# A decoder kernel on one core: sixteen batches in one pass of each loop instead of two passes of eight

## The edit

`G` becomes 16, so each loop is one pass over sixteen batches, and the hardware loop is gone. The state has one home, `X` and `XT`, for the whole program: the copies into and out of the loop's buffers go away. The running sums `R` (and `LH`) become rings of 8, and the expanded masks rings of 4, filled for one batch at a time by GpSimd. The inputs are issued in the opening block, the first four batches ahead of the rest, and each is awaited on its own semaphore where it is first used. The context is normalised batch by batch, inside the slots of L3_attn. Leads of several stages move by one or two slots, one more copy of transposed probabilities per h8r batch goes from VectorE to ScalarE, and the last sublayer's banks are divided otherwise. Indexing of `R` by `b % R_RING` runs through the whole kernel and is left out below.

```diff
...
-G = 8
+G = 16
...
-CTX_SLOT = 6
 PB = 8
 PT_RING = 5
 WINDOW = 64
+R_RING = 8
+MASK_RING = 4
+FIRST = 4
...
 EARLY = {
-    "mqa": [("q0", 6, "dve"), ("q1", 6, "dve"), ("kv", 5, "dve")],
+    "mqa": [("q0", 6, "dve"), ("q1", 4, "dve"), ("kv", 5, "dve")],
     "h8": [("qk", 10, "act"), ("v", 5, "dve")],
-    "h8p": [("qk", 9, "act"), ("v", 1, "dve")],
-    "h8r": [("qk", 9, "dve"), ("v", 5, "dve")],
-    "moe": [("router", 26, "dve"), ("gateT", 6, "act"), ("biases", 3, "dve")],
+    "h8p": [("qk", 10, "act"), ("v", 1, "dve")],
+    "h8r": [("qk", 9, "dve"), ("v", 6, "dve")],
+    "moe": [("router", 26, "dve"), ("gateT", 6, "act"), ("biases", 2, "dve")],
...
 LEAD = {
-    "scores": {"all": 3, "h8": 6, "h8p": 6, "h8r": 6, "moe": 4, "h64m": 5, "ffn": 4},
-    "max": {"all": 3, "h8": 6, "h8p": 6, "h8r": 6, "h64m": 4, "ffn": 4},
-    "front": {"all": 3, "h8": 5, "h8p": 4, "h8r": 5, "lin": 2},
+    "scores": {"all": 3, "h8": 6, "h8p": 6, "h8r": 6, "moe": 4, "h64m": 6, "ffn": 4},
+    "max": {"all": 3, "h8": 6, "h8p": 5, "h8r": 6, "h64m": 5, "ffn": 4},
+    "front": {"all": 3, "h8": 5, "h8p": 4, "h8r": 5, "lin": 2, "h64c": 2, "h64m": 4},
     "norm": {"all": 2, "h8": 4, "h8p": 3, "moe": 1, "ffn": 3},
...
-    "outs": {"all": -1, "h8": -2, "h8p": -2, "h8r": -2, "moe": -2, "lin": -2, "ffn": -2},
+    "outs": {"all": -1, "h8": -2, "h8p": -2, "h8r": -2, "lin": -2, "ffn": -2},
 }
 
...
-    "normalise_again": {"all": 6, "mqa": 5, "h8p": 7, "moe": 8, "h64m": 7, "ffn": 5},
+    "normalise_again": {"all": 6, "mqa": 5, "h8p": 7, "moe": 8, "h64m": 7, "ffn": 4},
...
-    "ffn": {"scores": (0, 1, 2), "second": (4, 5), "use": (6, 7)},
+    "ffn": {"scores": (0, 1, 2), "second": (3, 4), "use": (5, 6, 7)},
 }
 
 
-PT_ACT = {"h8": (3,), "h8p": (0, 1, 3), "h8r": (1, 3), "h64c": (1, 2, 3)}
+PT_ACT = {"h8": (3,), "h8p": (0, 1, 3), "h8r": (1, 2, 3), "h64c": (1, 2, 3)}
...
         self.spread, self.choice = {}, {}
+        self.masks, self.context = {}, {}
+        for s, (L, b) in enumerate(self.steps):
+            if self.kind(s) in ("h64c", "h64m"):
+                self.masks.setdefault(self.first[s] - 8, []).append(s)
+            if L == 0 and any(layer.kind == "h64m" for layer in layers):
+                self.context.setdefault(self.first[s] + 1, []).append(s)
...
-        state = sb("state", [P, B, D])
-
-        def run_loop(tag, plan, w, scope, last_loop, state_t=None, score_w=None):
-
-            X = sb(tag + "x", [P, G, D], scope=scope)
-            XT = sb(tag + "xt", [P, G, S], scope=scope)
-            R = sb(tag + "r", [P, G, D], scope=scope)
+        X = sb("state", [P, B, D])
+        XT = sb("state_t", [P, B, S])
+
+        def run_loop(tag, plan, w, scope, last_loop, given, score_w=None):
+
+            R = sb(tag + "r", [P, R_RING, D], scope=scope)
...
-                mask_u8 = sb(tag + "mask_u8", [P, G, S], U8, scope=scope)
-                key_mask = sb(tag + "key_mask", [P, G, 2, S], scope=scope)
...
+                key_mask = sb(tag + "key_mask", [P, MASK_RING, 2, S], scope=scope)
...
-            if not last_loop:
-                first_in = sem("first_in")
-                inputs = {"xT": XT, "x": X, "ctxT": CT, "mask_bk1": mask_u8}
-
...
             with nc.Block() as block:
 
-                if not last_loop:
-                    @block.sync
-                    def _(sp):
-
-                        for name in inputs:
-                            load(name, 0).then_inc(first_in, 16)
-                        for layer in plan.layers[1:]:
-                            sp.dma_start(w[layer.name][:, :], dram[layer.name]).then_inc(w_in[layer.name], 16)
-                        sp.wait_ge(first_in, 16 * len(inputs))
-
-                    @block.gpsimd
-                    def _(pool):
+                @block.gpsimd
+                def _(pool):
+                    if last_loop:
+                        pool.memset(key_mask[:, :, 1, :], 0.0)
+                    else:
                         pool.memset(Qz[0:64, :, :, 1, :], 0.0)
                         pool.memset(Qz[64:128, :, :, 0, :], 0.0)
-            iters = nc.Fori(0, NIT)
-            it = iters.__enter__()
...
-                elif last_loop:
-                    wait_once(eng, sems["state_in_act"], 1)
+                elif not last_loop:
+                    wait_once(eng, first_in["xT", int(s >= FIRST)], 16)
 
             def state_ready(eng, s):
 
                 if s in plan.before:
                     wait_once(eng, sems["x_ready"], plan.before[s] + 1)
-                elif last_loop:
-                    wait_once(eng, sems["state_in_dve"], 1)
+                elif not last_loop:
+                    wait_once(eng, first_in["x", int(s >= FIRST)], 16)
+
+            def sum_free(eng, s):
+
+                if s >= R_RING:
+                    wait_once(eng, sems["x_ready"], s - R_RING + 1)
...
-                    else:
-
-                        end = len(plan.steps) - 1
...
-                        load("mask_bk1", it + 1).then_inc(sems["next_in"], 16)
-                        sp.wait_ge(sems["proj_ready"], plan.at[end, "v1"] + 1)
-                        load("xT", it + 1).then_inc(sems["next_in"], 16)
-                        load("ctxT", it + 1).then_inc(sems["next_in"], 16)
-                        sp.wait_ge(sems["resid_ready"], sum(plan.layer(s).out_bias for s in range(end + 1)))
-                        load("x", it + 1).then_inc(sems["next_in"], 16)
-                        sp.wait_ge(sems["next_in"], 4 * 16)
...
-                                pe.wait_ge(sems["ctx_norm"], 1)
+                                pe.wait_ge(sems["ctx_norm"], b + 1)
...
-                    if last_loop:
-                        act.activation(XT[:, :, :], state_t[:, bass.ds(it * G, G), :], ACT.Copy).then_inc(sems["state_in_act"], 1)
...
-                        to = X[:, b, :]
-                        if plan.next_kind(s) is None and not last_loop:
-                            to = state[:, bass.ds(it * G + b, 1), :].rearrange("p a d -> p (a d)")
-                        dve.tensor_scalar(to, R[:, b, :], mv[:, b, 0:1], rstd[:, b:b + 1], ALU.subtract, ALU.mult).then_inc(sems["x_ready"], 1)
+                        dve.tensor_scalar(X[:, b, :], R[:, b % R_RING, :], mv[:, b, 0:1], rstd[:, b:b + 1], ALU.subtract, ALU.mult).then_inc(sems["x_ready"], 1)
...
-                    def normalise_context():
-
-                        dve.wait_ge(sems["ctx_in"], 16)
-                        for b in range(G):
-                            op = dve.bn_stats(st6b[:, b, :], CX[:, b, :])
-                        link(op)
-                        for b in range(G):
-                            op = dve.bn_aggr(mv2[:, b, :], st6b[:, b, :])
-                        link(op)
-                        dve.tensor_scalar(ve2[:, :], mv2[:, :, 1], EPS, None, ALU.add).then_inc(sems["ctx_stats"], 1)
-                        dve.wait_ge(sems["mask_in"], 16)
-                        dve.memset(key_mask[:, :, 1, :], 0.0)
-                        dve.tensor_scalar(key_mask[:, :, 0, :], mask_u8[:, :, :], -NEG, NEG, ALU.mult, ALU.add).then_inc(sems["keymask_ready"], 1)
-                        dve.wait_ge(sems["ctx_rstd"], 1)
-                        for b in range(G):
-                            op = dve.tensor_scalar(CX[:, b, :], CX[:, b, :], mv2[:, b, 0:1], rstd2[:, b:b + 1], ALU.subtract, ALU.mult)
-                        op.then_inc(sems["ctx_norm"], 1)
-
-                    if last_loop:
-                        dve.tensor_copy(X[:, :, :], state[:, bass.ds(it * G, G), :]).then_inc(sems["state_in_dve"], 1)
-                    else:
-                        dve.tensor_scalar(clip_hi[:, :, :], mask_u8[:, :, :], 10.0, -5.0, ALU.mult, ALU.add).then_inc(sems["keymask_ready"], 1)
+                        dve.tensor_scalar(LH[:, b % R_RING, :], X[:, b, :], mv2[:, b, 0:1], rstd2[:, b:b + 1], ALU.subtract, ALU.mult).then_inc(sems["norm2_ready"], 1)
+
+                    def context_stats(s):
+
+                        b = plan.steps[s][1]
+                        wait_once(dve, given_in["ctx"], 16)
+                        link(dve.bn_stats(st6c[:, b, :], CX[:, b, :]))
+                        link(dve.bn_aggr(mvc[:, b, :], st6c[:, b, :]))
+                        dve.tensor_scalar(vec[:, b:b + 1], mvc[:, b, 1:2], EPS, None, ALU.add).then_inc(sems["ctx_stats"], 1)
+
+                    def normalise_context(s):
+
+                        b = plan.steps[s][1]
+                        dve.wait_ge(sems["ctx_rstd"], b + 1)
+                        dve.tensor_scalar(CX[:, b, :], CX[:, b, :], mvc[:, b, 0:1], rstdc[:, b:b + 1], ALU.subtract, ALU.mult).then_inc(sems["ctx_norm"], 1)
+
                     for n in plan.slots():
-                        if last_loop and n == CTX_SLOT:
-                            normalise_context()
+                        for s in plan.context.get(n - 1, []):
+                            normalise_context(s)
+                        for s in plan.context.get(n, []):
```

(126 more changed lines are left out.)

27 lines of the change are left out of this document (9 added, 18 removed).

## The program it belongs to

```python
x = _layernorm(x + L0_attn(x))                    # mqa: 8 query heads, one key/value head, causal
x = _layernorm(x + L0_xattn(x, ctx_1024))         # h8: 16 heads of 8, causal
x = _layernorm(x + L0_ffn(x))                     # moe: 8 experts, top 2, silu gate
x = _layernorm(x + L1_attn(x))                    # h8p: windows of 64, relative bias
x = _layernorm(x + L1_xattn(x, ctx_1024))         # h8
x = _layernorm(x + L1_ffn(x))                     # lin: 8 linear experts, top 2
x = _layernorm(x + L2_attn(x))                    # h8r: rotary, causal
x = _layernorm(x + L2_xattn(x, ctx_1024, mask1))  # h64c: 16 heads of 64, scores clipped to +-5
x = _layernorm(x + L2_ffn(x))                     # fake-quantised; scales are maxima over all batches
x = _layernorm(x + L3_attn(x))                    # h8r
x = _layernorm(x + L3_xattn(ctx_1024, x, mask0))  # h64m: 256 keys per head, queries from layer_norm(x)
x = _layernorm(x + L3_ffn(x))                     # ffn: layer norm, 512 hidden, int8-style weights

def act_qdq(x):                                   # in L2_ffn, on the whole tensor
    scale = jnp.maximum(jnp.max(jnp.abs(x)) / qmax, 1e-12)
    return jnp.clip(jnp.round(x / scale), -qmax - 1.0, qmax) * scale
```

## Where the time went without the edit

| What | Before |
|---|---|
| time, median of 3 (lowest to highest) | 2006.95 us (2003.97 to 2009.08) |
| profiled execution: time / span | 2010.01 us / 2008.3 us |
| busy: TensorE (PE) / VectorE (DVE) / ScalarE (ACT) / GpSimd (POOL) | 1766.3 / 1399.8 / 1329.1 / 826.4 us |
| mean granted clock of TensorE | 0.943 |
| copy of 128x512 transposed probabilities by VectorE in loop a | 685 ns |
| first matmuls of loop a's pass 1 / pass 2 | 19.71 us / 640.22 us |
| first matmuls of loop c's pass 1 / pass 2 | about 1376 us / 1696.15 us |

### One profiled run, no edit

One profiled execution on the slowest core, in us unless ns is written; L12 is line 12 of the kernel. 1 busy time (PEld: TensorE's weight loads), 2 busy tenths in 40 slices (PEclk: granted clock), 3 DMA queues, 4 the chain that ended last, 5 costly groups with the idle time before them and its releaser, 6 DMA issues. The chain is left out here.

```text
span 2008.3 us, 40721 instructions
## 1 busy us (share of the span) xinstructions
PE 1766.3 (88%) x13945; PEld 1312.3 (65%) x13945; DVE 1399.8 (70%) x3927; ACT 1329.1 (66%) x5380; POOL 826.4 (41%) x951
## 2 busy tenths in 40 slices
PE   6998988889998998998979999517899996899998
PEld 5757955536886866875645787214577775467776
DVE  4686788998433677789899543875976664885665
ACT  2596589828774587569937876434766664776666
POOL 2471047717332363026826433012643343653335
PEclk9999999989999999989989999756999998899999
DMA  6000000000001000000000000200000000000000
GB/s 242 1 1 2 1 1 2 2 1 2 1 2 37 1 2 2 1 1 1 2 1 1 1 2 33 86 0 14 1 2 1 1 1 25 1 2 1 1 1 11
DMA packets 6984, 24.81 MB, mean 12 GB/s; under 512 B 752, under 2 KB 3440, under 8 KB 6128
## 3 DMA queue, kind: packets, MB, share of 16 engines
q1 hardware_dynamic: 6768, 22.09, 2.9%
HBM read 21.04 MB, written 1.05 MB: 11 GB/s over the span
## 5 line engine op out<-in xcount | busy, mean ns | idle before, releaser
L1414 POOL TENSOR_TENSOR a_probs<-a_probs,a_rinv 128x512 f32<-128x512 f32 x352 | 365.8, 1041 | 324.5 <-DVE a_rinv L1251 321.4
L1057 ACT ACTIVATE a_probs<-bank,a_negmax 128x128 f32<-128x128 f32 x896 | 327.2, 453 | 26.2 <-DVE a_negmax L1230 26.0
L1414 POOL TENSOR_TENSOR c_probs<-c_probs,c_rinv 128x512 f32<-128x512 f32 x192 | 199.9, 1041 | 195.2 <-DVE c_rinv L1251 193.0
L899 PEld LDWEIGHTS bank<-const,a_probs 128*128 128x128 f32 x1408 | 161.8, 147 | 131.3 <-issue 112.6
L1057 ACT ACTIVATION_READ_ACCUMULATOR a_probs<-bank,a_negmax 128x1 f32 x896 | 239.2, 294 | 0.0
L899 PE MATMUL bank<-const,a_probs 128*128 128x128 f32 x1408 | 231.7, 292 | 3.7 <-DVE a_probs_t L1258 1.8
L1424 POOL TENSOR_TENSOR a_rstd<-a_ve,neg_half 128x1 f32<-128x1 f32 x128 | 70.2, 549 | 349.6 <-DVE a_ve L1309 349.6
L1230 DVE TENSOR_REDUCE a_negmax<-bank 128x4 f32<-128x512 f32 x224 | 151.8, 680 | 19.3 <-PE bank L867 13.3
L867 PE MATMUL bank<-a_kz,a_qk 32*128 32x512 f32 x512 | 149.9, 662 | 4.6 <-POOL a_kz L1392 2.6
L1258 DVE COPY a_probs_t<-bank 128x512 f32<-128x512 f32 x192 | 131.4, 685 | 29.3 <-PE bank L899 29.3
L885 PE MATMUL bank<-a_xt,w_L_ffn 128*128 128x128 f32 x1024 | 136.9, 277 | 0.0
(11 more groups left out here) (268 smaller groups left out, 4451.6 us busy)
## 6 DMA issues: line engine op xcount, KB each, us to landing
w_L_ffn<-in_L_ffn SPq DMA_DIRECT2D x1, 3184.0 KB, 15.2
w_L_xattn<-in_L_xattn SPq DMA_DIRECT2D x1, 2112.0 KB, 22.7
w_L_xattn<-in_L_xattn SPq DMA_DIRECT2D x1, 2050.0 KB, 9.5
a_xt<-in_xT SPq DMA_DIRECT2D x3, 512.0 KB, 3.6
a_x<-in_x SPq DMA_DIRECT2D x3, 512.0 KB, 5.1
a_ct<-in_ctxT SPq DMA_DIRECT2D x3, 512.0 KB, 4.5
w_L_attn<-in_L_attn SPq DMA_DIRECT2D x1, 1345.5 KB, 17.9
w_L_attn<-in_L_attn SPq DMA_DIRECT2D x1, 1157.0 KB, 6.1
```

Of the source, the lines that this page charges most:

```text
L899: mm = pe.transpose(bank[:, j * S:(j + 1) * S], Pb[:, n % PB, j * S:(j + 1) * S], ident)
L1057: op = act.activation(p, bank_of("scores", n)[:, j * width:(j + 1) * width], ACT.Exp, bias=negmax[:, n % PB, j:j + 1], accum_out=rsum[:, n ...
L1414: pool.tensor_tensor(p, p, along(rinv[:, n % PB, 0:heads], 512 // heads), ALU.mult).then_inc(sems["norm_done"], 1)
```

## A guess before measuring

TensorE was taken to bound most of the kernel, so its idle or low-clock time could be won: 5 + 11 + 20 + 12 + 7 - 6 + 8 = 57 us, 60 with state copies, for 1946 us, between 1922 and 1972.

## Measured

Change in run time: -3.5%.

The kernel after takes 1936.31 us (median of 4, 1933.78 to 1944.23); the kernel before took 2008.01 us on the same chip. The ratio is 0.9651 with a 95% interval of [0.9616, 0.9686]: 72 us faster. The profiled executions have spans of 2008.3 and 1932.0 us, 76.3 us apart, and the two traces are compared by these.

What follows compares the result with a forecast made beforehand.

Steps and rivals of the forecast that it cites:

- The start: Before the first matmul: the state's loads go out with the first weights, before a block boundary; 5 us won.
- Loop a's seam: Between loop a's two passes, 620 to 640 us: 9.4 us of idle TensorE and some 1.5 us of clock go; 11 us.
- Loop c's seam: Between loop c's two passes, from 1680 us: 12.7 us of idle TensorE and 7.4 us of low clock go; 20 us.
- Sublayer changes: In loop a, three or four changes between sublayers are passed once instead of twice; 12 us won.
- The context: Normalisation in loop c's L3_attn goes batch by batch into slots: 7 us won, 6 us lost to small chained operations.
- The copy moved to ScalarE: In L3_attn, 0.69 us leaves VectorE in each of 16 batches; 11 us at most, 8 counted.
- The fear that ScalarE would become L2_attn's bound: The h8r steps turn into ScalarE's, already 18.4 of 20 us busy in L2_attn; part of the way to 2015 us.
- State copies and the entry of loop c: State copies dropped in loop c: a few us, taking the sum from 57 to 60 us.
- 2 us or more for each of 32 steps: Strongest opposite case: ScalarE-bound h8r steps, chained context work and ring waits stall L3_attn, for 2015 us; slower 0.03.

## Afterwards

### Why the prediction was right, and which of its terms were off

The prediction was 1946 us, within 1922 to 1972 us, as a sum of fixed costs: an earlier start, one seam less in each loop, fewer sublayer changes, no context stall, and a copy that leaves VectorE. The time was 1936.31 us, and the account holds. The main cause of the 72 us is that each of the two loops pays the cost of a pass once instead of twice: the drain, the barrier and the refill of an empty software pipeline, some 20 us in loop a and 18 in loop c, and behind them the changes of sublayer. The interval between batches stayed within 0.4 us in every sublayer where it is steady enough to be read (15.3 and 25.3 us before and after in the two longest). For loop c the proof is the run that kept its order of two groups of eight but joined them in one pipeline: from the last batch of L3_xattn in one group to the first of L3_attn in the next took 37.1 us instead of 59.3, and loop c kept 24.6 of the 32.8 us that it had won. For loop a the same is read from the traces alone; no run joins two groups there. That the new leads and copies are not behind it is shown: with those of the kernel before put back, the changed kernel took 1942.37 us, 6 us more.

- **The start: predicted 5 us, measured 3.5.** The state's loads are now issued at 1.6 us instead of 10.0, and the first matmul starts at 16.2 us instead of 19.7. What stands ahead of it now is GpSimd's clearing of a buffer, to 15.7 us.
- **Loop a's seam: predicted 11 us, measured some 20.** This term was too small. It was read from one stretch, 620 to 640 us, in which TensorE was idle 9.4 us, and 1.5 us were added for the clock, where the 10.6 us of busy time at 0.93 give 0.8. What a pass costs lies mostly behind that stretch: the second pass of L0_attn takes 87.3 us from its first matmul to its last batch, 14.5 us more than eight intervals of 9.1 us, with 5.7 us ahead of it from the last batch's `rstd` to that matmul. Little of it shows as TensorE's idle time: from 640 to 664 us it is busy 23.5 of 24 us, at a clock of 0.51 for the first four.
- **Loop c's seam: predicted 20 us, measured some 18.** From the kernel before with its context taken batch by batch to the one with two joined groups, loop a's last batch to loop c's last shrinks from 741.0 to 713.8 us, 27.2 us; 3.0 us of it lie ahead of loop c's first batch, and about 6 us belong to the new tables (with the old ones the changed kernel's loop c takes 5.8 us more). The sum came out; its split into 12.7 us of idle time and 7.4 us of low clock is not shown. The granted clock was 0.55 or less from 1688 to 1716 us, yet in the kernel before with its context taken batch by batch it came back 11 us behind the pass's first matmul instead of 20, in both passes, and the slot of the context was reached only 1.2 us sooner. The Trainium skill (TensorE: Matmul & The Clock Gate, Part 1) says that the array's clock starts throttled and that activity releases it, with the levels 1.2 and 2.4 GHz; at this seam the trace agrees, with no matmul from 1685.4 to 1696.2 us, a granted clock of 0.50 from 1692 to 1712 us, and 1.00 from 1716 us.
- **Sublayer changes: predicted 12 us for loop a, measured about 8 in each loop, and they are a balance.** In loop a the seven sublayers behind L0_attn sum to 8 us less, and to 4 us less with the leads and copies of the kernel before, so half of it is the new tables; L1_attn alone differs by 4 us between runs of the same code. In loop c the joined groups put the figure at 8.2 us. Five of the seven were won, 1.3 to 7.8 us each. But L2_xattn cost 14.4 us more than in two passes, and L3_xattn 10.9 us more, at the same intervals. TensorE is busy 20 of 20 us in both, and the tables have it do a batch's first projections up to ten units ahead, beside the last batches of the sublayer ahead. Those finish later for it (the last three intervals of L2_attn were 8.7, 9.9 and 13.2 us instead of 7.9), and its own last batches, with no projections to do beside them, finish sooner (L2_xattn's last three 13.6, 10.9 and 7.0 us instead of 15.3). Eight batches of L3_xattn took 191.0 us, 11.7 us less than eight intervals of 25.3 us. One pass gets this head start once, and pays for it once: L2_attn's 7.8 us less and L2_xattn's 14.4 us more belong together. The prediction had neither.
- **The context: predicted 7 us less 6, measured 9 us by the trace and 7 by the medians, on the kernel before.** The direction of both parts was right. What came earlier was 14.7 us in two passes; 10.7 us of it lie between the start of the context's slot and the first batch, 1.9 us ahead of loop c's first matmul, where the code is the same, and what made the rest is open. The term was read from TensorE's idle time, 3.6 us in each pass, and the whole pipeline stood behind a normalisation of 7.7 us. The price was 5.8 us, as thought.
- **The copy moved to ScalarE: predicted 8 us, all in L3_attn.** With this copy alone back on VectorE the changed kernel took 1951.91 us, 15.6 us more: 9.1 us in L3_attn and 7.2 in L2_attn by the trace. But that holds only beside the new lead of "v", which makes another of VectorE's operations longer; all tables and the moved copy together are worth some 6 us. The prediction gave L2_attn nothing and feared for it from ScalarE, busy 18.4 of 20 us; TensorE was busy 20.0 us in the same stretch, and VectorE's row of operations had no gap to speak of but two waits. The fear that ScalarE would become L2_attn's bound did not come true: its share rose to 19.4 of 20 us and the interval fell to 7.8 us.
- **State copies and the entry of loop c: predicted about 3 us.** From the middle part's last operation on VectorE, which halves a bias into `half_b`, to loop c's first matmul it took 7.9 us before (to 1378.5 us, not 1376) and takes 5.7 us now: 2.2 us.

What would have turned the time to the other side was 2 us or more for each of 32 steps of L2_attn and L3_attn; those intervals went from 7.9 to 7.8 and from 8.8 to 8.7 us. Those 64 us on top of 1946 would be 2010 us; the 2015 of the prediction does not come out of its terms.

### What to carry to other kernels

Split a software-pipelined loop's time into batches times interval and the rest; the time of a small operation that runs once for each batch gives both from the trace. Merging passes wins the rest once per pass removed, and a refill is under-read when only idle time is counted, as in loop a TensorE was busy in it. Subtract the head start that a stage gets from work done beside the stage ahead, less what it costs that stage: it is had once per pass too.

### What was not expected of the hardware

- GpSimd's power of 128x1 took 0.55 us, that of 128x4 1.03 us and that of 128x8 3.03 us: taking eight batches together saves 1.4 us of 4.4, and its length is then a wait.
- VectorE was busy 17 of 20 us in L2_attn, and yet one copy on it lengthened the interval by its own 0.60 us, from 7.77 to 8.37 us: the rest of each interval was two short waits for TensorE that stayed as long as they were. The Trainium skill (Perfetto Trace Analysis, Identifying the Most-Contended Engine) takes the occupancy of VectorE as a fair measure of how close a kernel is to the roofline; here the occupancy did not tell what the copy was worth.
- An addition of 128x256 on VectorE took 0.42 us by itself and 0.65 to 0.72 us where it overlapped a multiplication on GpSimd, in each of ten batches of L2_attn. A lead moved by one slot was enough to bring the two together; that the overlap is the reason was not tested by itself.
